# Moving a gated product and a block of transposes inside the third tile of a pipelined attention kernel

### Which function is being tuned?

```python
def ffn(x):                                   # first layer and second layer
    xp = shift_by_one_token(x)
    xr, xk = mu_r*x + (1-mu_r)*xp, mu_k*x + (1-mu_k)*xp
    return sigmoid(xr @ W_r.T) * (square(relu(xk @ W_k.T)) @ W_v.T)

x = x + 0.5 * ffn(layernorm(x))
x = x + attention(rms_norm(layernorm(x)))     # softmax over 64 keys, gate, W_out
x = x + 0.5 * ffn(layernorm(x))
```

### What was edited?

In the third tile (q = 2) the transposes of the first layer ("T1") go from behind the products, where they followed the gate matmuls ("G"), to the front of the products, right behind the transposes of z; ScalarE's copy of them goes from behind the copies of U to right behind the copy of zT. T1 and G swap their PSUM banks: T1 is now in bank 7 behind "out", G in bank 6 behind "zT". On VectorE the gated product of the second layer ("v2") goes from the start of q = 2, ahead of the maxima, to q = 1, behind the sums and ahead of the rest of the statistics.

```diff
 WORK = [(0, "F"), (0, "out"), (0, "v1"), (0, "k2"),
         (1, "F"), (1, "out"), (1, "r2"), (1, "v2"),
-        (2, "F"), (2, "out"), (2, "zT"), (2, "G"), (2, "T1"),
+        (2, "F"), (2, "out"), (2, "zT"), (2, "T1"), (2, "G"),
         (3, "F"), (3, "out"), (3, "T2"), (3, "k1"), (3, "r1")]
 WORK_BANK = {use: 6 + i % 2 for i, use in enumerate(WORK)}
@@ TensorE, units
                     if q == 2 and not late and group(s + 2):
                         turn(2, "zT", z, s_zTp, g + 3, s_z, s_zT)
+                    if q == 2 and not late and group(s + 3):
+                        turn(2, "T1", y[0], s_yTp[0], g + 4, s_y[0], s_yT[0])
                     if q == 2 and late and group(s + 2):
                         gates(2)
-                    if q == 2 and late and group(s + 3):
-                        turn(2, "T1", y[0], s_yTp[0], g + 4, s_y[0], s_yT[0])
@@ ScalarE
                         act.activation(zT[cur][:, WINDOW:], work(2, "zT"), ACT.Copy).then_inc(s_zT, 1)
+                    if q == 2 and group(s + 3):
+                        turned(2, "T1", 0, g + 3)
...
                     if q == 0 and group(s - 2):
                         relu(0, "k2", 1, g - 2)
-                    if q == 2 and group(s + 3):
-                        turned(2, "T1", 0, g + 3)
@@ VectorE
                 for q in range(QUADS):
                     quad = QUADS * g + q
-                    if q == 2 and group(s - 2):
-                        gated(1, "v2", 1, g - 2)
                     if scored(s, q):
                         together(maxima(q))
...
                     if scored(s, q):
                         for _ in sums(q):
                             next(beside, None)
+                    if q == 1 and group(s - 2):
+                        gated(1, "v2", 1, g - 2)
                     together(beside)
```

### What did one profiled run look like?

One profiled execution on the slowest core, in us unless ns is written; L12 is line 12 of the kernel. 1 busy time (PEld: TensorE's weight loads), 2 busy tenths in 40 slices (PEclk: granted clock), 3 DMA queues, 4 the chain that ended last, 5 costly groups with the idle time before them and its releaser, 6 DMA issues.

```text
span 906.2 us, 17098 instructions
## 1 busy us (share of the span) xinstructions
PE 834.1 (92%) x6557; PEld 597.0 (66%) x6557; DVE 723.9 (80%) x2056; ACT 614.5 (68%) x1183; POOL 112.0 (12%) x100
## 2 busy tenths in 40 slices
PE   3577999999999999999999999999999999999974
PEld 2554666677667766777667766776677666766563
DVE  3336888898889888888889889888888888887963
ACT  2464767868686777868687777867677677767542
POOL 1010000111211111111201111111201111101012
PEclk9788999999999999999999999999999999999988
DMA  9100000000000000000000000000000000000000
GB/s 265 39 24 22 1 24 2 22 2 13 24 13 23 13 24 1 18 19 14 23 13 23 13 24 1 13 24 13 23 14 23 13 24 1 13 23 13 1 13 24
DMA packets 18738, 20.29 MB, mean 22 GB/s; under 512 B 1888, under 2 KB 13024, under 8 KB 18528
## 3 DMA queue, kind: packets, MB, share of 16 engines
q1 hardware_dynamic: 17936, 19.17, 6.7%
q10 hardware_dynamic: 720, 0.02, 0.0%
HBM read 6.86 MB, written 4.19 MB: 12 GB/s over the span
## 4 chain that ended last, share of the span: by engine, by line
PE 55%; DVE 30%; ACT 11%; issue 2%; DMA 1%; POOL 1%; SPq 0%; POOLq 0%; DVEq 0%
PE ps L404 13%; PE ps L353 10%; PE ps L380 5%; DVE P L708 4%; ACT t L503 4%; ACT P_hi L495 4%; PE ps L291 4%; DVE m_half L645 4%; PE ps L363 3%; PE ps L365 3%; PE ps L364 3%; PE ps L284 3%; DVE shift_rows L654 3%; DVE d_half L664 2%; PE ps L386 2%
## 5 line engine op out<-in xcount | busy, mean ns | idle before, releaser
L404 PE MATMUL ps<-fold_vo,U 128*128 128x128 f32 x2048 | 243.9, 278 | 8.8 <-DVE tanh_r L691 6.6
L404 PEld LDWEIGHTS ps<-fold_vo,U 128*128 128x128 f32 x2048 | 240.3, 194 | 16.0 <-issue 10.2
L495 ACT ACTIVATE P_hi<-P 128x1024 f16<-128x1024 f32 x64 | 67.7, 1058 | 181.8 <-DVE P L708 181.8
L503 ACT ACTIVATE t<-ps 128x512 f32<-128x512 f32 x256 | 143.7, 603 | 10.3 <-PE ps L365 3.1
L523 ACT ACTIVATE U<-ps 128x512 f32<-128x512 f32 x256 | 131.7, 603 | 17.1 <-PE ps L386 17.1
L645 DVE TRANSPOSE_TENSOR_REDUCE m_half<-ps 128x16 f32<-128x512 f32 x128 | 89.6, 710 | 53.4 <-PE ps L353 46.7
L353 PE MATMUL ps<-t,zT 128*32 128x512 f32 x1024 | 123.9, 602 | 1.4 <-ACT ps L516 1.4
L719 DVE TENSOR_TENSOR P_lo<-P,P_hi 128x1024 f16<-128x1024 f32 x64 | 78.1, 1220 | 39.7 <-ACT P_hi L495 39.7
L363 PE MATMUL ps<-zT_hi,fold_qk_lo 128*128 128x512 f32 x256 | 101.8, 398 | 0.0
L365 PE MATMUL ps<-zT_hi,fold_qk_hi 128*128 128x512 f32 x256 | 101.3, 396 | 0.0
L364 PE MATMUL ps<-zT_lo,fold_qk_hi 128*128 128x512 f32 x256 | 100.8, 394 | 0.0
(11 more groups left out here) (90 smaller groups left out, 1206.0 us busy)
## 6 DMA issues: line engine op xcount, KB each, us to landing
z_own<-z_parts SPq DMA_DIRECT2D x16, 256.0 KB, 2.4
out_dram<-x SPq DMA_DIRECT2D x16, 256.0 KB, 2.3
z_prev<-z_parts SPq DMA_DIRECT2D x16, 192.0 KB, 2.5
t<-in_L_attn_W_qkv_dram SPq DMA_DIRECT2D x1, 1536.0 KB, 8.5
z_prev<-z_parts SPq DMA_DIRECT2D x16, 48.0 KB, 2.1
x<-in_L_attn_x_dram SPq DMA_DIRECT2D x2, 256.0 KB, 6.2
t<-in_L_attn_W_out_dram SPq DMA_DIRECT2D x1, 512.0 KB, 10.2
cst<-in_constants_dram SPq DMA_DIRECT2D x1, 344.0 KB, 5.1
```

The lines of the kernel that those rows point to most:

```text
L404: op = mm(work(q, "out")[:, 0:128], U[:, h, :, :].rearrange("p b q -> p (b q)"), fold_vo[:, h, :], start=(h == 0), stop=(h == HEADS - 1))
L495: act.activation(P_hi[:, :, :], P[q % 2][:, :, :], ACT.Copy).then_inc(s_phi, 1)
L503: act.activation(t[(s + ahead) % 2][:, h, :], prod(j), ACT.Copy).then_inc(s_tev, 1)
```

### How long did it take before?

| | before |
|---|---|
| time, median of 3 runs | 909.53 us (908.06 to 909.89) |
| the profiled execution | 908.0 us, span 906.2 us |
| granted TensorE clock, mean | 0.978 |
| TensorE busy (matmul) | 834.1 us, 92% |
| VectorE busy | 723.9 us, 80% |
| ScalarE busy | 614.5 us, 68% |
| chain that ended last | TensorE 55%, VectorE 30%, ScalarE 11% |

### Did it help?

Slower: a run takes 1.5% more time than it did.

The changed kernel takes 922.49 us (median of 4 runs, 921.79 to 923.63) against 909.43 us before (median of 4 runs): ratio 1.0146, 95% interval 1.0131 to 1.0161. It is 13 us slower, where 7 us less was forecast. The profiled executions have spans of 906.2 and 921.8 us.

The account below looks back on a forecast made before the run. TensorE was taken to bound the steady slots, with only its waits left to win: 0.5 to 0.63 us in each of 13 slots, about 7 us, nothing elsewhere, giving 902.5 us, range 899.5 to 908.0.

Parts of the forecast that it names:

- The transposes, moved ahead of the products, fall into their wait for t: Third tile, steady slots: first-layer transposes (0.63 us) fit into TensorE's waiting, gaining 0.5 to 0.63 us in 13 slots.
- The gated product, done ahead of the statistics, lets the projection start earlier, which makes room: Third tile: projection starts up to 0.44 us earlier; with the 0.38 us wait for t, 0.82 us of room.
- The statistics end some 0.7 us later, and the idle time ahead of P_hi absorbs it: Third tile: statistics ending 0.7 us later delay the normalisation; 1.25 us of idle time ahead of P_hi absorbs this.
- Nothing in the other slots: Slots other than the 13 with both products and first-layer transposes: no change in time.
- The way to be slower that was named: Late normalisation or earlier transposes' copy eats ScalarE's slack: next scores shift 0.3 us in 13 slots, 913.5 us; slower 0.08.

### Why was the prediction wrong?

The forecast was 902.5 us (899.5 to 908.0); the changed kernel took 922.49 us. The main cause: the gated product, done earlier on VectorE, starts GpSimd's add of it earlier too, in the middle of the small operations of the statistics, and one of these stands still until the add is over, 1.28 us in place of 0.17 us, in all 14 slots that have it. With the add made to wait for the end of the statistics, and nothing else changed, the kernel took 907.56 us: 14.9 of the lost microseconds came back.

- **The transposes, moved ahead of the products, fall into their wait for t: 0.5 to 0.63 us in each of 13 slots.** The mechanism was right, and the size nearly. The step from the products to the next scores went from 2.88 to 2.40 us, 0.48 us a slot, and with this move alone the kernel took 902.21 us against 910.44 us (ratio 0.9908). The wait for t was thought too small for the transposes (0.38 against 0.63 us), but by the starts of the matmuls they take 0.43 us of it, and 0.55 us were there.
- **The gated product, done ahead of the statistics, lets the projection start earlier, which makes room.** It did start earlier (its waits for the gated product fell from 6.6 to 0.2 us over the run), but it bought nothing: with the add out of the way, the third tile took 13.05 us with the gated product moved and 13.05 us without. The start of the products is set by the chain from the maxima over P, P_hi, the exponentials and the copies of t on VectorE and ScalarE, 10.65 us after the scores in both; TensorE, done earlier, waited 0.63 us for t instead.
- **The statistics end some 0.7 us later, and the idle time ahead of P_hi absorbs it.** This is the step that failed. The 0.7 us counted only the gated product's own time on VectorE and took every other instruction to last as long as before. That 0.7 us did no harm: the gated product stood ahead of the maxima before, too, and with the add out of the way the maxima started 2.57 us after the scores, as before. But counted from the scores the statistics ended about 1.7 us later, 1.1 us of it the stopped instruction, and the maxima stand behind them on the same engine, at the head of the chain that sets the products. So 1.1 us went straight into the third tile: -0.48 + 1.10 = +0.6 us in each of 11 slots. The add had run beside the maxima, which it did not slow (1.31 us for the pair beside it, 1.30 us without); who starts behind the moved instruction, and beside what, was not asked.
- **Nothing in the other slots.** This failed as well. In the slots 13 to 15 there are no transposes to gain from, and the gated product's loss stands alone: 3.7 us, 0.5 us with the add out of the way. Behind the last slot VectorE waits for the gated product's matmuls 4.32 us with the statistics of the last group, which bounds the end, queued behind it. With the old order in these last slots alone, the kernel took 918.24 us, 4.3 us less. A further 1.6 us of the longer tail is the last projection at a lower granted clock (5.47 us at 0.70, 3.84 us at 1.00), which is not shown to come from the change.
- **The way to be slower that was named** (the late normalisation or the earlier copy of the transposes eats ScalarE's slack, 913.5 us) is not what happened: the third tile went from 13.53 to 13.05 us with the transposes and their copy moved alone, and to the same 13.05 us with the gated product moved too and the add out of the way, so neither cost anything there.

With the gated product's move alone the kernel took 931.59 us, 21.2 us more than before. The two repairs, each against the kernel before that ran beside it, gave back 15.9 us (the add) and 5.3 us (the last slots), which is that loss.

The Trainium skill, "SBUF — State Buffer", section "Who interferes with whom", says that a VectorE instruction with two SBUF inputs contends with a GpSimd instruction that reads SBUF; its section "Summary: rules for kernel authors" says that of the two the one that issues second blocks until the other is done. The trace agrees: line 635, with two SBUF inputs, started 0.03 us behind the add and ended 0.03 us behind its end, and 0.17 us became 1.28 us. The section "Who interferes with whom" also says that on this chip `tensor_reduce` never contends. The trace agrees here as well, with the maxima at 1.30 to 1.31 us for the pair with the add beside them or not; but the maxima read PSUM. Of reductions that read SBUF the trace has one pair beside GpSimd, the sums at 844.79 us of the changed kernel, and they took the usual 1.30 us.

### What carries over to other kernels?

When an instruction moves, follow the engine that it releases: ask what that engine starts then, and what it will run beside. In this kernel GpSimd's add cost VectorE nothing beside the maxima, and its whole remaining duration beside a tiny operation with two SBUF inputs; one wait on GpSimd turned 922.49 us into 907.56 us. Take apart a change that moves two things: the transposes alone gave 902.21 us, the fastest of these kernels, and the gated product's move only took from it. On an engine that works in order, also check the first and last slots by themselves: an operation that finds its input ready in the steady state may wait for it there, with the critical chain behind it.

### What did the runs show of the hardware that was not expected?

A stopped VectorE instruction shows as busy time, not as a wait: the waits of the changed kernel name no wait of VectorE for GpSimd at line 635, and the signs are 14.6 us more busy time on this line for the same 60 instructions, and 14 of them at 1.26 to 1.28 us beside a median of 0.17 us. Busy time alone does not say what it costs: `factor_rows`, stopped by GpSimd in 25 places in place of 12, shows 10.4 us more, and the kernel with only the transposes moved has these 25 as well and is the fastest. Not every small operation stops: in the changed kernel's tail, beside the add from 902.02 to 903.28 us, four of `bn_aggr` (0.38 us in all) went through, and the `tensor_scalar` behind them took 0.72 us in place of 0.17 us and ended at 903.31 us.
